# Cross attention of the second layer: a constant product of 512 columns per step is left out

## The diff under test

The two lines that issue the constant product in `turn` are dropped. Nothing else differs; the product's result was never read.

```diff
         def turn(n):
 
             wait_copied(pe, turned_there_last(n))
-            if n >= 6:
-                keep_warm(nc, const, turn_bank(n)[:].rearrange("p (h t) -> p h t", h=HG), 1)
             pe.wait_ge(exped, n + 1)
```

## The computation

```python
query  = _split_heads(q @ Wq + bq)      # 16 heads of depth 8
key_   = _split_heads(k @ Wk + bk)
value  = _split_heads(v @ Wv + bv)
logits = jnp.einsum('bhqd,bhkd->bhqk', query, key_) / jnp.sqrt(DEPTH)
attn   = jax.nn.softmax(logits, axis=-1)
out    = jnp.einsum('bhqk,bhkd->bhqd', attn, value)
...
x = _layernorm(x + concat @ Wo + bo, axis=-1)
```

## Baseline

| | |
|---|---|
| time, median of 3 runs | 712.5 us (710.12 to 722.95) |
| the profiled execution's own time | 716.4 us |
| its span on the slowest core (core 1) | 714.6 us (706.9 to 714.6 over the cores) |
| PE busy | 549.6 us (77%) |
| DVE busy | 548.4 us (77%) |
| ACT busy | 409.9 us (57%) |
| POOL busy | 388.8 us (54%) |
| mean granted TensorE clock, core 1 | 0.898 |
| constant products in this stage | 26 (18 into `xa_pT`, 8 into `xa_side`), first at 568.5 us |
| last transposes of this stage | 621.7 us |

### One profiled run, no edit

How to read it: one execution, slowest core, us unless ns; L and a number is a source line. 1 busy time by engine, 2 the same in 40 slices (tenths; PEclk the granted TensorE clock), 3 DMA queues, 4 the chain that set the end, 5 groups by cost and what they waited for, 6 DMA issues and landing times. The chain is left out here.

```text
span 714.6 us, 12077 instructions; the slowest of 8 cores (706.9 to 714.6 us)
## 1 busy us (share of the span) xinstructions
PE 549.6 (77%) x4021; PEld 357.8 (50%) x4021; DVE 548.4 (77%) x976; ACT 409.9 (57%) x986; POOL 388.8 (54%) x354
## 2 busy tenths in 40 slices
PE   3799968438798947786867777866688899969995
PEld 1355645214465624554545454645555556635563
DVE  2566976547766599999999999999995537766876
ACT  2567723125644756767677777657565577527552
POOL 3446323434334267978787989877783333114452
PEclk9799997759999988899999999989798789969999
DMA  6820000000000184963627170807100000000000
GB/s 159 235 52 1 3 1 0 1 30 1 1 2 1 25 213 100 280 165 107 177 79 206 34 235 4 235 0 179 60 1 0 2 1 3 3 1 1 2 16 16
DMA packets 20240, 47.02 MB, mean 66 GB/s; under 512 B 6579, under 2 KB 9476, under 8 KB 19410
## 3 DMA queue, kind: packets, MB, share of 16 engines
q1 hardware_dynamic: 20178, 46.25, 23.8%
HBM read 45.46 MB, written 0.79 MB: 65 GB/s over the span
## 5 line engine op out<-in xcount | busy, mean ns | idle before, releaser
L2532 DVE TENSOR_TENSOR_SCAN ss_state_ps<-ss_decay_ps,ss_push 128x512 f32<-128x512 f32 x128 | 151.2, 1222 | 13.3 <-ACT ss_decay_ps L2387 7.6
L2687 POOL TENSOR_TENSOR ss_push<-ss_b_all,ss_drive 128x1024 f32<-128x1024 f32 x64 | 150.5, 2352 | 9.7 <-DVE ss_drive L2081 9.0
L2387 ACT ACTIVATE ss_decay_ps<-ss_delta,ss_neg_a 128x254 f32<-128x254 f32 x256 | 107.7, 463 | 37.3 <-DVE ss_state_ps L2532 34.1
L2543 DVE TENSOR_TENSOR ss_part<-ss_state_ps,ss_c_all 128x1024 f32<-128x1024 f32 x64 | 78.4, 1225 | 2.2
L2181 PE MATMUL ss_y_ps<-ss_folded_part,w_first_ident 128*128 128x256 f32 x128 | 45.0, 435 | 44.3 <-POOL ss_folded_part L2699 44.1
L2185 PE MATMUL ss_y_ps<-ss_part,w_first_ident 128*128 128x256 f32 x256 | 74.8, 420 | 0.0
L2699 POOL TENSOR_TENSOR ss_folded_part<-ss_part 128x256 f32<-128x256 f32 x64 | 46.7, 730 | 33.2 <-DVE ss_part L2543 33.2
L2185 PEld LDWEIGHTS ss_y_ps<-ss_part,w_first_ident 128*128 128x128 f32 x256 | 54.3, 212 | 8.9
L1913 POOL TENSOR_TENSOR em_hid_low<-em_hid,em_hid_high 128x512 f16<-128x512 f32 x24 | 27.8, 1162 | 50.5 <-ACT em_hid_high L1669 50.3
L2181 PEld LDWEIGHTS ss_y_ps<-ss_folded_part,w_first_ident 128*128 128x128 f32 x128 | 21.9, 201 | 61.1 <-POOL ss_folded_part L2699 55.9
L1913 POOL TENSOR_TENSOR gm_hid_low<-gm_hid,gm_hid_high 128x512 f16<-128x512 f32 x24 | 27.8, 1160 | 42.9 <-ACT gm_hid_high L1669 42.4
(11 more groups left out here) (439 smaller groups left out, 1548.1 us busy)
## 6 DMA issues: line engine op xcount, KB each, us to landing
ss_b_all<-bc_dram SPq DMA_DIRECT2D x32, 512.0 KB, 11.0
ss_c_all<-bc_dram SPq DMA_DIRECT2D x32, 512.0 KB, 11.4
w_moe_d_gate<-d_gate SPq DMA_DIRECT2D x1, 1024.0 KB, 11.1
w_moe_d_up<-d_up SPq DMA_DIRECT2D x1, 1024.0 KB, 13.4
w_moe_d_down<-d_down SPq DMA_DIRECT2D x1, 1024.0 KB, 14.3
w_moe_e_gate<-e_gate SPq DMA_DIRECT2D x1, 1024.0 KB, 18.5
w_moe_e_up<-e_up SPq DMA_DIRECT2D x1, 1024.0 KB, 20.3
w_moe_e_down<-e_down SPq DMA_DIRECT2D x1, 1024.0 KB, 21.7
```

The costliest lines, as they stand in the source:

```text
L2387: last = nc.scalar.activation(seq(decay_at(n)[:, i, :]), seq(delta[:, slot, h, :]), ACT.Exp, scale=neg_a[:, h, CH * c + i:CH * c + i + 1])
L2532: nc.vector.tensor_tensor_scan(flat(state_ps[:, n % SLOTS]), flat(decay_at(n)), flat(push_all[:, n % PUSHES]), 0.0, ALU.mult, ALU.add).the ...
L2543: nc.vector.tensor_tensor(part[:, first:first + 2], state_ps[:], rows, ALU.mult).then_inc(weighted, 1)
L2687: nc.gpsimd.tensor_tensor(push_all[:, first:first + 2], rows, drive[:, slot].unsqueeze(2).to_broadcast([128, 2, CH, N]), ALU.mult).then_in ...
```

## Expected

TensorE was taken to bound the kernel from 592 us to the stage's end; gains of 3.7 us and 1.3 us, 5.0 us in sum, took 712.5 to 707.5 us, say 708 us, with a range of 702 to 728 us.

## On the chip

Change in run time: +2.8%.

The changed kernel is slower: 731.98 us as the median of six runs (730.75 to 740.6) against 717.73 us (710.12 to 729.13) for the kernel before on the same chip; the ratio is 1.0277, with a 95% interval of 1.0243 to 1.0311. The profiled execution took 730.75 us. Some executions of every kernel here, the one before too, show all or most of the cores of one die slow together, and the ratios leave them out, so that the ratio above rests on two executions of the changed kernel (732.43 and 730.87 us). In both of these the cores at 726.8 to 730.6 us lie on both dies, beside others at 702 to 709 us.

The account below looks back on a forecast made before the run.

Parts of the forecast that it names:

- What bounds the stage: From 592 us to the stage's end TensorE bounds the kernel, busy 23.79 of 24 us at clock 1.00.
- The gain: Dropped products on the path: 17 x 0.22 = 3.7 us from 592 us on, 5.0 us in all, reaching the end.
- the earlier ones: Three products outside the 17 ran at half clock, each holding the transposes back by 0.42 us: 1.3 us more gain.
- 1.35 us a step: VectorE's time per step from 592 us on, claimed to stay below the 1.47 us that TensorE still needs.
- The products set at nothing: Remaining six products, where TensorE had idle time and waited for ScalarE and GpSimd; no gain counted for them.
- The danger of the clock: From 580 to 592 us, without the product, TensorE's busy share nears 2.92 of 4 us, where the clock fell to 0.69.
- A fall over about five steps: Steps that TensorE bounds take twice 1.47 us; the fall costs some 7 us and ends at 715 us.
- The strongest way to the other side: Clock stays at half from 592 us on: 17 x 1.47 = 25 us more, about 733 us; slower by over 2%: 0.20.

## Afterwards

### Why the prediction was wrong

**The main cause.** The kernel is slower because the dropped products had kept TensorE at clock 1.00 through a wait. In step 12 TensorE waits 1.64 us for ScalarE's copy; without the products around the wait the granted clock of three of eight cores fell to 0.50 at its end (580.4 to 582.5 us) and stayed there to the end of the stage, over 50 us. The last 14 steps took 38.0 us on such a core, against 24.0 us before, and 21.6 us on a core that held its clock. With the products put back in steps 6 to 15 alone, around the wait, the kernel took 710.88 us (0.997 of the kernel before) and no core fell. With the products put back in steps 16 to 31 alone, three cores fell at the wait and came back after some 20 us, and the kernel took 717.95 us (1.009).

How the product keeps the clock up is shown only in part. A quarter of its columns in the same ten steps did not do it (seven of eight cores fell), so the amount of work or the time by which it shifts the steps counts; these two were not separated. Nor does the wait alone decide: all eight cores have it with 1.64 us, and the four cores that still read 0.50 from 572 to 576 us, and came back only shortly before it, did not fall.

**What bounds the stage** from 592 us on was read rightly: TensorE, busy 23.79 of 24 us at full clock. The wait of the earlier steps could be seen in the trace of the kernel before too, as 1.47 to 1.48 us on every core.

**The gain** was forecast as 0.22 us for each of 17 steps, 3.7 us, and 5.0 us with the earlier ones. The mechanism is right and its size was too large: on a core that held its clock the 14 steps from the first to the last transposes into the second bank went from 24.0 to 21.6 us, 0.17 us each. With the products of steps 6 to 15 kept and the other sixteen dropped the kernel gained 2.1 us in all. The prediction had let VectorE run at 1.35 us a step, a mean over 24 us. In the changed kernel's core 1 it is busy all the time for a stretch:

```profile
600.00:604.00 4.00, 4.00 (x71) 2.82 (x69) 3.97 (x9) 2.62 (x12) 3.40 (x4) 1.00 0.00 0
604.00:608.00 4.00, 4.00 (x79) 2.70 (x69) 3.93 (x10) 3.27 (x13) 0.00 (x0) 1.00 0.02 6
```

3.97 and 3.93 of 4 us (VectorE, the third figure after the length) leave little to gain there. This is an explanation from the traces, not tested alone.

**The products set at nothing.** The prediction counted nothing for six products, because TensorE had idle time where they stood and waited for ScalarE and GpSimd. These are the ones around the wait, and without them the clock fell. The trace of core 1 before the change has one wait of TensorE for ScalarE there, of 1.47 us, and none for GpSimd.

**The danger of the clock** was named, and at the right place. Between 580 and 592 us TensorE was busy 10.47 of 12 us on core 1 before the change, products included, at clock 1.00; in the changed kernel the clock fell at 580.4 to 582.5 us. But the share alone does not tell which core falls: over 580 to 584 us TensorE was busy 2.36 of 4 us on core 5, which fell, and 2.36 of 4 us on cores 2 and 3, which read 1.00. What failed is the length of the fall. A fall over about five steps, priced at 7 us, was the author's estimate, and so was the small chance of the long one (0.20 for slower by over 2%). In the trace of the kernel before, the dip of core 1 to 0.50 lasted from 562 to 578 us. No run shows a fall of five steps at this wait: the shortest ones lasted some 20 us (products from step 16 on). In the changed kernel a fallen core was busy 24.00 of 24 us and its clock stayed at 0.50; the fall lasted over 50 us, and the span was 728.9 us against 702.7 us on a core that held its clock.

The strongest way to the other side, a clock at half for the last 17 steps, was priced at 733 us, and 731.98 us was measured. That the two agree is in part luck. At half clock a step took 38.0 / 14 = 2.71 us against 21.6 / 14 = 1.54 us, so it was 1.76 times as long and not twice. That is 1.17 us a step and not the 1.47 us reckoned with, and the fall began some 10 us earlier, at 581 us and not at 592 us.

**Eight cores.** The prediction reckoned with one core. The time is that of the slowest of eight, so a fall on any core is enough: 29 of 48 core spans stayed below 720 us, but in none of the six executions did all eight. An event with a chance of 40% on a core is close to certain for the kernel (if independent, 1 - 0.6^8 = 98%).

### What to carry to other kernels

Before a matmul whose result nobody reads is dropped, look at the granted clock on every core around each wait of TensorE, not at its busy share: here the product counted most at a wait of 1.47 us, which the clock came through at 1.00 with it. Price a fall by its whole length up to the stage's end, and take the chance over all cores, as the slowest sets the time. Where the waits lie only in one part of a stage, the work may be kept there alone (steps 6 to 15 here, 0.997) and dropped where TensorE is dense (busy 23.84 to 23.98 of 24 us from 592 us on, clock 1.00 without products).

### What the runs showed of the hardware

- At half clock, with TensorE busy in every microsecond by the profile, the granted clock stayed at 0.50 for over 50 us (584 to 640 us on core 5 of the changed kernel). The same steps without a product kept the full clock that they started with (1.00 over 592 to 616 us on all eight cores with products in steps 6 to 15 alone). So in these runs the same instructions went on at either level, 0.50 or 1.00, by the clock that they started with.
- With a bf16 product of 512 columns in each step from 16 on, three fallen cores were back at full clock at 601 to 604 us, about 10 us after the first product. With none from step 16 on (a product of 128 columns before), six fallen cores were back at 611 to 614 us and one at about 622 us, and the three of the changed kernel not within the stage. That the product brings the clock back sooner is likely, not shown. At the wait, one of 128 columns in the same place did not keep the clock up on seven of eight cores.
- One and the same kernel has cores that fall and cores that don't in one execution. In three profiled executions without the full product at the wait, 13 of the 14 cores at full clock throughout 572 to 576 us fell, and none of the 10 that came back to it later. With products in steps 6 to 9, all eight had the same 1.64 us wait and full clock before it, and none fell (708.96 us; the other three executions took 730.1 to 730.7 us).
